# Crossed relus, an inverse DFT moved ahead of the transposes, and TensorE's row loop written out

### Which function is being tuned?

```python
B, H, W, C = 8, 512, 512, 32
# layer 0
xf = jnp.fft.rfft2(gn(x), axes=(1, 2))
out_low = jnp.einsum('bxyc,xycd->bxyd', xf[:, :32, :32, :], L0_conv_W)
x = x + jnp.fft.irfft2(pad(out_low), s=(512, 512), axes=(1, 2))
# layer 1
def step(carry, row):                 # row: (B, W, C), one of the 512 rows of gn(x)
    r = relu(conv_row(row + carry) + b)   # 5 taps along W, 32 -> 32 channels
    return r, r
_, rows = lax.scan(step, zeros, gn(x).transpose(1, 0, 2, 3))
x = x + rows.transpose(1, 0, 2, 3)
```

### What does the change do?

Three things. On ScalarE the relu of group 1 comes ahead of that of group 0: group 1's waits for the convolution alone, group 0's for it and for VectorE's piece of group 0; VectorE's piece of group 1 waits for group 1's relu. The waits of TensorE on the relus follow the new order, and the convolution waits for both of row t-1 at its head. TensorE's three calls of steps, the loop among them, become one loop in the program that writes the kernel, so that all 512 rows stand as straight code; VectorE and ScalarE keep their loops. And TensorE's inverse DFT of row t+9 stands directly behind the convolution of row t.

```diff
--- before.py
+++ after.py
@@ -559,12 +559,11 @@
 
             def convolve(t):
                 pe.wait_ge(u_done, 2 * t + 1)
-                wait(pe, r_done, 2 * t - 1)
+                wait(pe, r_done, 2 * t)
                 for m in range(3):
                     for g in range(G):
                         if m == 0 and g == 1:
                             pe.wait_ge(u_done, 2 * t + 2)
-                            wait(pe, r_done, 2 * t)
                         if m == 0:
                             pe.sem_inc(conv_begun, 1)
                         for half in range(2):
@@ -577,7 +576,7 @@
 
 
             def transpose_r(t, t_slot, g):
-                pe.wait_ge(r_done, 2 * t + g + 1)
+                pe.wait_ge(r_done, 2 * t + 2 - g)
                 if g == 0:
                     wait(pe, out_done, 2 * t)
                 else:
@@ -615,20 +614,19 @@
                     t = STEPS * it + s
                     slot, q = (s + 9) // 4, (s + 9) % 4
                     convolve(t)
+                    if not (known and t + 9 >= H):
+                        column_idft(t + 9, 4 * it + slot, slot, q)
                     if not (known and t == 0):
                         transpose_r(t - 1, s + STEPS - 1, 0)
                     if not (known and t + 5 >= H):
                         prep_t(t + 5, s + 5)
                     if not (known and t == 0):
                         transpose_r(t - 1, s + STEPS - 1, 1)
-                    if not (known and t + 9 >= H):
-                        column_idft(t + 9, 4 * it + slot, slot, q)
 
             pe.wait_ge(conv_in, 16 * 20)
-            steps(0)
-            with pe.Fori(1, H // STEPS - 1) as it:
+
+            for it in range(H // STEPS):
                 steps(it)
-            steps(H // STEPS - 1)
             for g in range(G):
                 transpose_r(H - 1, STEPS - 1, g)
 
@@ -687,11 +685,10 @@
 
 
             def relu(t, t_slot, g):
-                if isinstance(t, int) and t == H - 1:
-                    act.wait_ge(conv_done, 2 * t + g + 1)
-                else:
-
-                    act.wait_ge(u_done, 2 * t + g + 3)
+                act.wait_ge(conv_done, 2 * t + g + 1)
+
+                if g == 0 and not (isinstance(t, int) and t == H - 1):
+                    act.wait_ge(u_done, 2 * t + 3)
                 wait(act, rt_done, t - 1)
                 nc.scalar.activation(r[g][t_slot % 2], ps[4 + g][:, :], ACT.Relu, bias=bias[:, 0:1]).then_inc(r_done, 1)
 
@@ -722,8 +719,8 @@
                 known = isinstance(it, int)
                 for s in range(STEPS):
                     t = STEPS * it + s
+                    relu(t, s, 1)
                     relu(t, s, 0)
-                    relu(t, s, 1)
                     if not (known and t + 5 >= H):
                         normalise(t + 5, s + 5)
 
@@ -930,6 +927,8 @@
 
                 slot, row = (s + 1) // 4, (s + 1) % 4
                 dve.wait_ge(conv_done, 2 * t + g + 1)
+                if g == 1:
+                    dve.wait_ge(r_done, 2 * t + 1)
                 if row == 0:
                     dve.wait_ge(gx_done, 2 * (t + 1) + 4 * g + 4)
                 nc.vector.scalar_tensor_tensor(
```

### Where does the old version spend its time?

One profiled execution on the slowest core, in us unless ns is written; L12 is line 12 of the kernel. 1 busy time (PEld: TensorE's weight loads), 2 busy tenths in 40 slices (PEclk: granted clock), 3 DMA queues, 4 the chain that ended last, 5 costly groups with the idle time before them and its releaser, 6 DMA issues.

```text
span 3828.5 us, 107527 instructions
## 1 busy us (share of the span) xinstructions
PE 3432.3 (90%) x38156; PEld 1780.0 (46%) x38156; DVE 2521.6 (66%) x4789; ACT 2053.6 (54%) x4100; POOL 56.4 (1%) x96
## 2 busy tenths in 40 slices
PE   6988888946749999999999999999999999999998
PEld 2333333335625555545545544455444545555444
DVE  4555555515328777777777777677777777777776
ACT  4555555534525555555555555555555555555554
POOL 1000000000000000000000000000000000000000
PEclk9999999957879999999999999999999999999999
DMA  9999999947877777777777777777777776777774
GB/s 367 369 362 367 358 370 366 323 53 138 184 199 221 216 218 211 211 213 206 212 218 216 212 216 211 204 211 216 213 217 210 220 214 199 216 220 216 216 222 140
DMA packets 1283928, 897.30 MB, mean 234 GB/s; under 512 B 118065, under 2 KB 1232177, under 8 KB 1250481
## 3 DMA queue, kind: packets, MB, share of 16 engines
q1 hardware_dynamic: 1280384, 887.05, 76.6%
q0 software_dynamic: 3120, 3.76, 0.3%
HBM read 584.43 MB, written 306.18 MB: 233 GB/s over the span
## 4 chain that ended last, share of the span: by engine, by line
PE 74%; DMA 12%; SPq 6%; issue 5%; DVE 2%; ACT 1%; DVEq 0%; ACTq 0%
PE ps L573 39%; PE ps L534 13%; DMA arena<-in_x_dram 11%; PE ps L594 8%; PE ps L417 7%; PE ps L551 6%; SPq L291 1%; SPq L307 1%; SPq L256 1%; PE ps L506 1%; SPq L325 1%; SPq L268 1%; PE ps L489 1%; DMA row_spectra<-arena 1%; DVE arena L935 1%
## 5 line engine op out<-in xcount | busy, mean ns | idle before, releaser
L573 PE MATMUL ps<-arena,conv_w 64*64 64x512 f32 x12288 | 1563.5, 610 | 105.3 <-issue 105.2
L696 ACT ACTIVATE arena<-ps,bias 128x512 f32<-128x512 f32 x1024 | 686.7, 687 | 1191.6 <-DVE arena L935 1189.3
L935 DVE SCALAR_TENSOR_TENSOR arena<-ps,neg_bias,arena 128x512 f32<-128x512 f32 x1022 | 720.5, 747 | 667.3 <-PE ps L573 667.3
L573 PEld LDWEIGHTS ps<-arena,conv_w 64*64 64x64 f32 x12288 | 718.6, 135 | 844.3 <-issue 783.2
L948 DVE TENSOR_TENSOR arena<-ps,arena 128x512 f32<-128x512 f32 x1024 | 657.5, 684 | 27.9 <-PE ps L594 17.3
L534 PE MATMUL ps<-arena,tables 64*64 64x512 f32 x4096 | 562.0, 619 | 40.1 <-DVE arena L927 37.5
L417 PE MATMUL ps<-arena,tables 128*64 128x512 f32 x2048 | 491.1, 633 | 110.3 <-DMA arena<-in_x_dram 110.2
L650 ACT ACTIVATE arena<-arena 128x512 f32<-128x512 f32 x640 | 409.8, 644 | 323.2 <-DMA arena<-in_x_dram 317.2
L594 PEld LDWEIGHTS ps<-tables,arena 64*128 64x128 f32 x8192 | 336.3, 139 | 432.2 <-issue 432.1
L712 ACT ACTIVATE arena<-ps,norm 128x256 f32<-128x256 f32 x1024 | 492.4, 568 | 2.8 <-PE ps L551 2.8
L594 PE MATMUL ps<-tables,arena 64*128 64x64 f32 x8192 | 449.6, 229 | 2.6 <-issue 2.0
(11 more groups left out here) (70 smaller groups left out, 1003.2 us busy)
## 6 DMA issues: line engine op xcount, KB each, us to landing
arena<-in_x_dram SPq DMA_DIRECT2D x256, 1024.0 KB, 8.9
arena<-in_x_dram SPq DMA_DIRECT2D x1024, 256.0 KB, 4.3
out_dram<-arena SPq DMA_DIRECT2D x512, 256.0 KB, 3.0
out_dram<-arena SPq DMA_DIRECT2D x1024, 128.0 KB, 2.3
row_spectra<-arena SPq DMA_DIRECT2D x16, 2048.0 KB, 22.3
arena<-row_spectra SPq DMA_DIRECT2D x128, 256.0 KB, 3.2
arena<-in_L_conv_W_dram SPq DMA_DIRECT2D x32, 128.0 KB, 4.4
arena<-modes_out SPq DMA_DIRECT2D x32, 128.0 KB, 4.1
```

Of the source, the lines that this page charges most:

```text
L573: last = nc.tensor.matmul(ps[4 + g][to:to + 64, :], conv[rows, m, :], moving(g, m)[rows], start=(m == 0), stop=(m == 2))
L696: nc.scalar.activation(r[g][t_slot % 2], ps[4 + g][:, :], ACT.Relu, bias=bias[:, 0:1]).then_inc(r_done, 1)
L935: nc.vector.scalar_tensor_tensor(u[g][:, :, :, 1:P + 1], ps[4 + g][:, :].rearrange("p (a q j) -> p a q j", a=2, q=2), neg_bias[:, 0:1], gx ...
```

### How fast was the old version?

| what | value |
|---|---|
| median of 3 runs | 3824.83 us (3814.97 to 3835.05) |
| the profiled execution | 3830.4 us, its span 3828.5 us |
| TensorE matmul busy | 3432.3 us, 90% |
| VectorE busy | 2521.6 us, 66% |
| ScalarE busy | 2053.6 us, 54% |
| chain that ended last | TensorE 74%, DMA 12%, DMA issue 6%, issue 5%, VectorE 2%, ScalarE 1% |
| L573, convolution, 12,288 matmuls | 1563.5 us busy, 105.3 us idle before, of it 105.2 on issue |
| L935, next input, on VectorE | 720.5 us busy, 667.3 us idle before, on TensorE L573 |
| L696, relu, on ScalarE | 686.7 us busy, 1191.6 us idle before, mostly on VectorE L935 |

### What was expected?

TensorE was taken to set the pace of the row scan. From 3825 us, 110 us net for loop edges and 35 us for crossed relus under the new ring were subtracted: 3680 us, range 3610 to 3760, 8 times in 10.

### What happened to the run time?

The edit saved 3.3% of the run time.

The changed kernel takes 3697.7 us (median of 4 runs, 3692.39 to 3707.19), against 3828.6 us beside it (3814.97 to 3835.05). The ratio is 0.967 (0.963 to 0.970): 131 us faster.

The account below looks back on a forecast made before the run.

Parts of the forecast that it names:

- the loops' edges: Between 16-row passes in the row scan: 170 us saved on TensorE less about 60 us given back, net 110 us.
- the other two parts: Crossed relus and inverse DFT moved forward: of at best 113 us, only 35 us kept as gain.
- the edges of TensorE's loop: Between 16-row passes: 3.6 us idle plus a convolution of 4.73 instead of 2.80 us; 5.5 us at 31 edges, 170 us.
- Two us an edge given back by the other loops (60 us): VectorE's and ScalarE's kept loops: edges hidden under TensorE's come back at 2 us each, less slack, about 60 us.
- The crossed relus, up to 113 us: TensorE's convolution: relus end earlier, at best every convolution takes 2.58 us, 0.22 us less over 512 rows.
- The ring through VectorE: Moved inverse DFT delays transposes that VectorE's adds wait for; ring a little longer than TensorE's row, so 35 of 113 us kept.
- The way to slower: Stall of instruction supply stays or spreads, and the ring lengthens rows: 3925 us; slower by over 0.5% had chance 0.07.
- a stall that stays or spreads in the written-out stream: First half of the slower case, on TensorE: the stall is of instruction supply, not of the loop.
- a ring that adds 0.2 us to each row: Second half of the slower case: the new ring through VectorE adds 0.2 us to each of 512 rows.

### Why the prediction came out as it did

The prediction was 3680 us, within 3610 to 3760; 3697.7 was measured. The direction and the cause of the gain were right. Two of its terms missed, in opposite directions, and one of them had the wrong sign: the loops' edges were to bring 110 us net and brought 150, and the other two parts were to bring 35 us and cost 25.5. That the sum came within 18 us of the measured time is in part luck.

**The main cause: the edges of TensorE's loop.** With TensorE's rows written out and nothing else changed, the kernel took 3672.2 us against 3822.15 beside it, 149.9 us faster, which is more than the whole change brought. The other two parts together cost 25.5 us of it (3697.7 - 3672.2). With both kept and the loop put back, the kernel took 3902.2 us, slower than before. In the trace of the kernel before, TensorE stood idle 3.59 us on average at 29 edges, 104.0 us in all, and the convolution behind took 4.91 us on average instead of some 2.8; behind the one at 2056.84 us the granted clock was 0.57. Within a pass a row takes 4.93 us before and 4.92 with the rows written out, so nothing but the edges changed.

The prediction took 5.5 us an edge and 31 edges, 170 us. The size of one edge was right and their number was not: TensorE stalled only on the 29 returns to the loop's start, not on entering or leaving it, and 29 times 5.5 us are 160. Between the two profiled executions the scan, from the first to the last start of the row add, fell from 2673.4 to 2512.1 us: 161.3 us, 5.6 an edge. By the medians it is 149.9 us, 5.2 an edge; the profiled execution of the kernel before was one of its slower ones.

The Trainium skill ("Runtime: NRT & Kernel Launch", Instruction fetch mechanics) says that a taken branch to a place outside the window of fetched instructions must wait for a fetch, while straight code is prefetched in order. The trace agrees: the page's instruction queue (q8) moved 6.05 MB in 369 packets in both kernels with the loop and 4.80 MB in 293 in both shown without it, so the stream that is longer as a program was fetched with less traffic. At the start of the stall before the convolution at 2056.84 us, between 2053.5 and 2055 us, that queue moved one packet of 0.02 MB. The page doesn't split the queue by engine, and no run shows that the fetch alone fills the 3.2 us.

**Two us an edge given back by the other loops (60 us): this did not happen.** VectorE and ScalarE kept their loops, and the prediction, which had no row for it and said so, let their edges take back 60 us. With rows written out and relus crossed, 464 rows fit into 2200 us, which is 4.74 us a row and just what TensorE's own work adds up to (2.58 + 0.39 + 0.50 + 0.25 + 1.02). 2200 us hold 29 passes. In them VectorE waits for ScalarE 29 times, 5.1 us in all, and ScalarE for VectorE's input piece 29 times, 7.0 us in all, once in 75.8 us or 16 rows; that can be read as their edges, and TensorE's rows show nothing of it. VectorE waited for the convolution there in every row, up to 0.9 us, and what its edges take is hidden in that slack. In the changed kernel, where VectorE is part of a ring (below), 442 rows in 2200 us are 4.98 us each, just the mean of its rows within a pass, so nothing was given back there either.

**The crossed relus, up to 113 us: the mechanism right, the size 96 us.** The prediction read the convolution's times of 2.58 and 3.02 us, in turn, as its second group starting late behind the relu. With relus crossed on top of the written-out rows, every convolution took 2.58 us and the kernel 95.9 us less (3672.2 to 3576.3). The 113 us took every late convolution at 3.02 us; they took 2.91 and 3.02 us by turns, so the mean is 2.77 and not 2.80, and 0.19 us over 512 rows are 97.

**The ring through VectorE: seen, and priced too low. This is the step that failed.** The moved inverse DFT closes a ring between TensorE and VectorE. The prediction said that hand-overs of some 0.1 us each way would make this ring a little longer than TensorE's own row, and kept 35 us of the 113 as a gain: it took off 78 us, 0.15 us a row. The ring cost 122 us, 0.24 us a row, and the relus had only 96 to give, so 25.5 us were lost. The ring: the inverse DFT waits for VectorE's adds of the previous one; those stand behind the add of a finished row; that add waits for the second transposes; and these stand behind the inverse DFT of one row earlier. In the timeline of the changed kernel:

```profile
2003.95 0.41 PE L593 MATMUL ps<-tables,arena 64*128 64x64 f32 x8
...
2004.41 1.29 DVE L947 TENSOR_TENSOR arena<-ps,arena 128x512 f32<-128x512 f32 x2 [0.51 <-PE ps L593]
...
2006.55 0.41 DVE L924 TENSOR_TENSOR arena<-ps,arena 128x256 f32<-128x256 f32 x1
...
2007.11 1.09 PE L534 MATMUL ps<-arena,tables 64*64 64x512 f32 x8
```

The transposes end at 2004.36, VectorE starts at 2004.41 and ends at 2006.96, the inverse DFT starts at 2007.11: 2.75 us, and the convolution that runs beside this takes 2.74. The hand-overs, 0.05 and 0.15 us, were as predicted. What was missing is that an inverse DFT that waits starts only when the convolution has ended, and one that doesn't starts 0.17 us before that end. The same two groups, in the changed kernel and then with VectorE's adds for the inverse DFT done first, so that it doesn't wait:

```profile
2004.29 2.81 PE L572 MATMUL ps<-arena,conv_w 64*64 64x512 f32 x24
2007.11 1.09 PE L534 MATMUL ps<-arena,tables 64*64 64x512 f32 x8
```

```profile
2001.59 2.81 PE L572 MATMUL ps<-arena,conv_w 64*64 64x512 f32 x24
2004.23 1.04 PE L534 MATMUL ps<-arena,tables 64*64 64x512 f32 x8
```

From the start of the convolution to that of the inverse DFT it is 2.82 us with the wait and 2.64 without. In the chain of waits, which counts no overlap, the inverse DFT has 1.09 us with the wait and 0.86 without. So the ring is 2.75 + 1.09 + 0.39 + 0.50 + 0.25 = 4.98 us, against 4.74 for TensorE's own row, and 0.24 us over 512 rows are 123 us. (Ends of matmuls are modelled, so how these 0.24 us divide is less certain than their sum.) The size is shown by two runs that each cut the ring in another place: with the inverse DFT put back behind the transposes 3576.3 us, and with it left where it is but VectorE's adds for it done first 3575.6 us, both some 122 us under the changed kernel.

**Why a ring eats a gain whole.** With the rows written out and the inverse DFT moved, the kernel takes 3697.7 us with the relus crossed and 3698.4 without. The late relus lengthen TensorE's own row to 4.92 us; the ring asks for 4.98 either way. The longer of the two sets the row, they don't add. So crossing the relus is worth 96 us beside the old place of the inverse DFT and nothing measurable beside the new.

**The way to slower** that was named had two halves. The first, a stall that stays or spreads in the written-out stream, was not seen: TensorE's issue stalls on the convolution between 1240 and 3800 us fell from 104.5 us in 30 times to 3.2 us in 8. The second, a ring that adds 0.2 us to each row, came true with 0.24 against TensorE's own row; it was the price of the moved inverse DFT and not enough to turn the sign.

### What carries over to other kernels?

An engine that is busy 90% of the time may still lose some 4% at the edges of its loop, and the clock it loses there is part of the price: look at the chain across one edge, and compare it with a stretch of straight code before taking "issue" for noise. Before an instruction is moved forward on the engine that sets the pace, follow what it waits for all the way round: if the engine that feeds it stands behind something that this instruction now delays, the two form a ring, and its length, with the start of the waiting matmul counted, is the new floor of the row. When a change has several parts, measure the corners: here one part paid for all, one was worth 96 us only where the ring that another closed was absent, and the full change is 121 us slower than the best pair of its parts. A ring can also be cut on the other engine: swapping two groups of adds on VectorE kept all three parts and took 3575.6 us, as little as the best pair.

### What did the runs show of the hardware?

A loop's edge is not one fixed price. TensorE stalled on each of the 29 returns to the loop's start, 2.78 to 4.45 us, and not on entering or leaving the loop. The same loop cost 7.1 us an edge instead of 5.2 when its pass ended with short transposes instead of the inverse DFT's long matmuls and the relus were crossed (4.88 us idle on average, against 3.59); why is open.

And 0.16 us moves about in the row with the order of the shapes: directly behind the inverse DFT the convolution takes 2.58 us and behind the transposes 2.74, while the inverse DFT takes 1.02 us behind the transposes and 0.86 directly behind the convolution; a row is 4.74 us either way. The Trainium skill ("TensorEngine Tiling (Array Packing)", Key Properties) says that a change of the tiling mode empties TensorE. The trace agrees in so far as the 0.16 us stands each time where the shape in the profile goes from 64*128 to 64*64; that emptying is its cause was not tested by itself.
